# A two-layer transformer kernel: the first attention's wave handled by pairs, late values made by key and spread by DMA

### What does this kernel compute?

```python
# layer 0: attention with ternary weights and activations rounded to 8 bits
def bit_linear(x, w):                     # root-mean-square norm, quantise, product
    return act_quant(rms_norm(x)) @ weight_quant(w).T
q = bit_linear(layernorm(x), wq)          # 16 heads of 8
k, v = bit_linear(ctx, wk), bit_linear(ctx, wv)   # 8 heads, shared by two
out = softmax(q @ k.T / sqrt(8)) @ v
out = layernorm(out) * gamma + beta
x = x + tanh(g) * bit_linear(out, wo)
# layer 0: mixture of 8 experts, the best 2 of each token
gate = softmax(layernorm(x) @ router_w); w2, i2 = top_k(gate, 2)
x = x + tanh(g) * sum_e weight_e * (silu(xn @ w1[e]) @ w2[e])
# layer 1: plain cross-attention to ctx, then a feed-forward part whose
# weights are mixed per batch by a gate that is averaged over the tokens
x = x + tanh(g) * (attention1(layernorm(x), ctx) @ Wo.T + bo)
g = mean_tokens(relu(xn @ gate_w1.T + b) @ gate_w2.T + b2)
x = x + tanh(g_ffn) * ffn(xn, W1 + g.TW1, W2 + g.TW2)
```

### What was edited?

Layer 0's output norms go in three units, batches 0 and 1, 2 and 3, 4 to 7, in place of two waves, and the pieces of the first two units stand at earlier steps. The late part (4 to 7) starts behind the first routing, and its turn, its products, the second routing and the count of slots stand at other places among the experts. The values of batches 4 to 7 of layer 0 are made by key in one product of four terms, copied by ScalarE, and spread by twelve DMAs to rows that GpSimd has cleared. GpSimd's root of the queries of layer 1 stands among the scattering DMAs. In layer 1 the turn and the gate of group 1 move from the loop to behind it.

```diff
...
+
+LATE_VALUES = 2
 POST_STEP = 2 * (WB - 1) + TURN_O
+
+POSTS = [(0, 2), (2, 2), (4, 4)]
+SCALED_AT, SQUARES_AT, QUANT_AT, POST_TURN = [6, 10], [7, 11], [8, 12], [12, 13]
...
                 product(("v0", b), ring,
                         lambda p: [(p[0:CH, c * 64:(c + 1) * 64], y4[:, b, c * CH:(c + 1) * CH],
                                     w0q[:, Z_V:Z_O]) for c in range(NC)])
+
+            def late_values():
+                wait_read(pe, ("y0T", 1))
+                product("v0k", "t",
+                        lambda p: [(p[0:NK, k * 64:(k + 1) * 64], y4[:, WB + k, 0:NK], w0q[:, Z_V:Z_O])
+                                   for k in range(WB)])
...
                     open_bank(pe, key, "o", signalled=False)
                     if layer:
                         pe.wait_ge(sem(f"spread_values{b // WB}"), 16 * len(RUNS))
+                    elif b >= WB:
+                        pe.wait_ge(sem("spread_late_values"), 16 * len(RUNS) * SIDES)
                     else:
                         wait_read(pe, ("v0", b))
                 wait_read(pe, (f"S{layer}", n))
...
-                    if layer == 0 and i == POST_STEP + 6:
-                        pe.wait_ge(sem("w0q"), 3)
-                        for half in range(2):
-                            post0_half(half)
...
+            def turn_post0(u):
+                pe.wait_ge(sem("lin_post0"), u + 1)
+                first, n = POSTS[u]
+                turn(("post0T", u), "t",
+                     lambda p: [(p[:, k * TOK:(k + 1) * TOK], lin_of(first + k), 128) for k in range(n)])
+
+            def post0(u):
+                pe.wait_ge(sem("w0q"), 3)
+                wait_read(pe, ("post0T", u))
+                first, n = POSTS[u]
+                product(("post0", u), "t",
+                        lambda p: [(p[:, k * TOK:(k + 1) * TOK], linT[:, tokens(first + k)], w0q[:, Z_O:Z_ALL])
+                                   for k in range(n)])
...
-            def expert_out(n, beside):
+            def expert_out(n):
...
                                         moe2[:, n % E0, c, :], start=(c == 0), stop=(c == CK0 - 1))
-                    if k == 1:
-                        beside(n)
                 ins.then_inc(bank_full(("y", n)), 1)
...
             def beside_layer0(i):
-                if i % 2 == 0 and i // 2 + 1 < B:
+                if i == LATE_VALUES:
+                    late_values()
+                if i % 2 == 0 and i // 2 + 1 < WB:
                     context_values(i // 2 + 1, "t" if i else "o")
...
                 if i in K0_LATE:
                     keys0(K0_LATE.index(i), 1)
-                if i == POST_STEP + 5:
-                    turn_post0(0)
+                if i in POST_TURN and i > POST_TURN[0]:
+                    post0(POST_TURN.index(i) - 1)
+                if i in POST_TURN:
+                    turn_post0(POST_TURN.index(i))
+                if i == POST_TURN[1] + 1:
+                    post0(1)
                 if i == POST_STEP + 7:
+                    turn_experts_half(0)
                     values_by_key(0)
                 if i == POST_STEP + 8:
-                    turn_experts_half(0)
+                    turn_experts_half(1)
                     values_by_key(1)
-                if i == POST_STEP + 9:
-                    turn_experts_half(1)
-                    idle_products(1)
 
...
             route(0)
             for n in range(AHEAD):
                 hidden(n)
-            def beside_expert(n):
+
+            for n in range(EXPERTS):
+                expert_out(n)
                 if n == 1:
-                    turn_post0(1)
+                    turn_post0(2)
+                if n == 3:
+                    turn_experts(1)
+                if n + AHEAD < EXPERTS:
+                    hidden(n + AHEAD)
+                if n == 1:
+                    post0(2)
                 if n == 3:
                     route(1)
                 if n == 4:
                     count_slots()
-
-            for n in range(EXPERTS):
-                expert_out(n, beside_expert)
-                if n == 1:
-                    post0(1)
-                if n + AHEAD < EXPERTS:
-                    hidden(n + AHEAD)
-                if n == 2:
-                    turn_experts(1)
             turn_queries(1, 0)
...
-                    if m < BESIDE and i == step + 3:
+                    if m == 0 and i == step + 3:
                         turn_ffn(m)
-                    if m < BESIDE and i == step + 4:
+                    if m == 0 and i == step + 4:
                         ffn_gate(m)
 
             attention(1, beside_layer1)
-            idle_products(2)
+            turn_ffn(1)
+            idle_products(1)
             turn_post1(LATE + 1)
-            idle_products(2)
+            ffn_gate(1)
             post1(LATE + 1)
             idle_products(1)
             turn_ffn(BESIDE)
...
             load("tw0", tw[0][:, :, :], io["tw0"])
...
+            sp.wait_ge(sem("late_cleared"), NC)
+            wait_read(sp, "v0k")
+            for h, c, f0, f1 in RUNS:
+                for r in range(SIDES):
+                    sp.dma_start(vm0[f0 - c * CH:f1 - c * CH, WB:B, c, r, h * HD:(h + 1) * HD],
+                                 vkey0[f0 - h * NK:f1 - h * NK, :, r, h * HD:(h + 1) * HD]).then_inc(
+                                     sem("spread_late_values"), 16)
+
             sp.wait_ge(sem("constants"), 2)
...
             inverse_root(("q0", 1))
+            for c in range(NC):
+                pool.memset(vm0[:, WB:B, c, :, 0:HG * HD], 0.0).then_inc(sem("late_cleared"), 1)
+            inverse_root(("mid0", 0))
+            inverse_root(("rms0", 0))
 
             pool.wait_ge(sem("pv_done"), 7)
             for c in range(NC):
                 pool.memset(vm1[:, :, c, :, 0:HG * HD], 0.0).then_inc(sem("v1_cleared"), 1)
-            inverse_root(("mid0", 0))
-            inverse_root(("rms0", 0))
+            inverse_root(("mid0", 1))
+            inverse_root(("rms0", 1))
             for half in range(2):
                 inverse_root(("moe0", half))
-            inverse_root(("mid0", 1))
-            inverse_root(("rms0", 1))
+            inverse_root(("mid0", 2))
             routed(0)
+            inverse_root(("rms0", 2))
...
             for pick in range(2):
                 for k in range(WB):
+
+                    if pick and k == 2:
+                        inverse_root(("q1", 0))
                     pool.indirect_dma_start(
                         slots_in, bass.IndirectOffsetOnAxis(slot_u[:, pick * WB + k:pick * WB + k + 1], 0),
                         lin[:, 1, k, :], None).then_inc(sem("scattered"), 16)
-            inverse_root(("q1", 0))
             add_bias(0)
...
             def turned_context(layer, i):
-                key, n = (f"y{layer}T", i), HG
...
                     round_queries(1)
+                if i == LATE_VALUES:
+                    move("v0k", vkey0[:, :, :, :], bank("v0k")[0:NK, 0:WB * 64].rearrange(
+                        "s (b g e) -> s b g e", b=WB, g=SIDES))
...
-                if i == POST_STEP + 2:
-                    squares_post(0)
-                if i == POST_STEP + 5:
-                    turned("post0T", 0)
+                if i in SQUARES_AT:
+                    squares_post(SQUARES_AT.index(i))
+                if i in POST_TURN:
+                    turned_post0(POST_TURN.index(i))
...
                 if i == POST_STEP + 7:
+                    turned_half(0)
                     values_by_key(0)
                 if i == POST_STEP + 8:
-                    turned_half(0)
-                if i == POST_STEP + 9:
                     turned_half(1)
                     values_by_key(1)
 
             attention(0, beside_layer0)
             act.wait_ge(sem("scaled_bq"), 1)
             act.activation(spare[:, :], tg[:, 0:2], ACT.Silu)
-            squares_post(1)
             hidden(0)
+            squares_post(2)
             hidden(1)
             for n in range(EXPERTS):
+                if n == 1:
+                    turned_post0(2)
+                if n == 3:
+                    turned("moeT", 1)
                 hidden(n + AHEAD)
-                if n == 0:
-                    turned("post0T", 1)
-                if n == 2:
-                    turned("moeT", 1)
                 if n in MASKS_AT:
...
-                    if m < BESIDE and i == step + 3:
+                    if m == 0 and i == step + 3:
                         turned_group("ffnT", m)
-                    if m < BESIDE and i == step + 4:
+                    if m == 0 and i == step + 4:
                         ffn_gate(m)
 
             attention(1, beside_layer1)
+            turned_group("ffnT", 1)
             turned_group("post1T", LATE + 1, bias=bias1[:, 4:5])
+            ffn_gate(1)
             turned_group("ffnT", BESIDE)
...
-                    if layer == 0 and i == POST_STEP + 4:
-                        post_quantised(0)
```

(99 more changed lines are left out.)

### What does the profiler show before the change?

The page is one execution under the profiler, slowest core; times in us unless marked ns, Lnnn a source line. Parts: engine busy times, 40 slices in busy tenths (PEclk is TensorE's granted clock), DMA queues, the critical chain, the costliest instruction groups (busy, mean ns, idle before and its releaser), DMA issues.

```text
span 230.9 us, 5020 instructions
## 1 busy us (share of the span) xinstructions
PE 212.4 (92%) x1835; PEld 162.3 (70%) x1835; DVE 137.6 (60%) x457; ACT 111.4 (48%) x257; POOL 47.3 (20%) x76
## 2 busy tenths in 40 slices
PE   0797999999998899999999999989999998999895
PEld 0673667576677668777685996656656776899894
DVE  5688766566887788577565233647735355555311
ACT  4588385453544643247724664444344545003362
POOL 1702000023303231017640004731300112040000
PEclk9999999999999999999999999999999999999999
DMA  6999940000000232003875321100000000020011
GB/s 196 290 362 424 380 138 3 0 3 0 3 0 4 18 24 16 0 1 119 276 220 172 106 69 46 49 26 0 0 4 3 0 0 3 1 91 3 13 37 45
DMA packets 25791, 18.16 MB, mean 79 GB/s; under 512 B 11566, under 2 KB 22942, under 8 KB 25511
## 3 DMA queue, kind: packets, MB, share of 16 engines
q1 hardware_dynamic: 25255, 16.79, 24.1%
q0 software_dynamic: 512, 1.05, 1.4%
HBM read 14.24 MB, written 3.28 MB: 76 GB/s over the span
## 4 chain that ended last, share of the span: by engine, by line
PE 81%; DVE 9%; ACT 3%; DMA 3%; issue 2%; SPq 1%; POOL 0%; ACTq 0%; DVEq 0%
PE ps_s L310 19%; PE ps_a L310 17%; PE ps_o L427 10%; PE ps_t L303 8%; PE ps_t L310 8%; PE ps_o L534 7%; PE ps_o L310 4%; PE ps_t L747 3%; DMA const<-in_const 3%; PE ps_o L571 2%; DVE mx L1288 2%; PE ps_s L316 2%; DVE st L1209 1%; DVE lin L1274 1%; ACT q L938 1%
## 5 line engine op out<-in xcount | busy, mean ns | idle before, releaser
L1025 ACT ACTIVATE p<-ps_s 103x768 f32<-103x768 f32 x32 | 25.9, 811 | 33.0 <-PE ps_s L310 33.0
L1288 DVE TENSOR_REDUCE mx<-ps_a 128x8 f32<-128x616 f32 x30 | 23.9, 797 | 17.8 <-PE ps_a L310 17.5
L427 PE MATMUL ps_o<-p,vm 103*36 103x128 f32 x384 | 27.1, 277 | 0.0
L427 PEld LDWEIGHTS ps_o<-p,vm 103*36 103x36 f32 x384 | 18.9, 112 | 8.6 <-issue 7.4
L534 PEld LDWEIGHTS ps_o<-moe,p 128*128 128x128 f32 x160 | 19.4, 192 | 3.8 <-issue 3.3
L534 PE MATMUL ps_o<-moe,p 128*128 128x128 f32 x160 | 20.0, 276 | 0.0
L1188 ACT ACTIVATE q<-ps_o,mb 128x128 f32<-128x128 f32 x32 | 9.1, 368 | 21.5 <-PE ps_o L310 14.9
L854 POOL TENSOR_SCALAR nin<-mv 128x2 f32<-128x2 f32 (+2 forms) x15 | 3.2, 214 | 66.6 <-DVE mv L1212 59.9
L855 POOL TENSOR_TENSOR rstd<-nin,neghalf 128x4 f32<-128x4 f32 (+3 forms) x18 | 15.9, 881 | 1.5
L938 ACT ACTIVATE linT<-ps_t 128x128 f32<-128x128 f32 (+2 forms) x26 | 9.8, 379 | 12.5 <-PE ps_t L303 12.5
L310 PE MATMUL ps_s<-q,kblk 64*103 64x128 f32 x192 | 14.4, 282 | 0.5 <-ACT p L1025 0.5
(11 more groups left out here) (218 smaller groups left out, 422.2 us busy)
## 6 DMA issues: line engine op xcount, KB each, us to landing
tw<-in_tw SPq DMA_DIRECT2D x2, 2048.0 KB, 12.3
mw<-in_moe SPq DMA_DIRECT2D x13, 256.0 KB, 3.2
moe<-in_moe SPq DMA_DIRECT2D x2, 1024.0 KB, 9.3
slots_in<-mw SPq DMA_DIRECT2D x1, 832.0 KB, 16.5
x<-in_x SPq DMA_DIRECT2D x1, 512.0 KB, 6.0
base<-in_base SPq DMA_DIRECT2D x2, 256.0 KB, 5.4
slots_out<-mw SPq DMA_DIRECT2D x1, 512.0 KB, 18.0
slots_out<-p SPq DMA_DIRECT2D x8, 64.0 KB, 2.1
```

Source lines behind the costliest of these rows:

```text
L427: ins = pe.matmul(o[64 * r:64 * r + VW, a * TOK:(a + 1) * TOK], vm[layer][:, b, c, a, r, :], p32[0:CH, n % PRING, r, c * TOK:(c + 1) * TOK ...
L1025: act.activation(p32[0:CH, n % PRING, :, :], bank(key)[0:CH, :, 0:NC * TOK], ACT.Exp).then_inc(bank_free(key), 1)
L1288: dve.tensor_reduce(mx[:, b % 3, a, :].rearrange("t (r c) -> t r c", r=SIDES)[:, :, 32:32 + HG], bank(key)[:, :, 0:KEYS].rearrange("t r (h ...
```

### What were the times without the change?

| what | value |
|---|---|
| median of the timed runs | 231.87 us |
| profiled execution, its own time | 232.75 us |
| its span | 230.9 us |
| TensorE busy | 212.4 us (92%) |
| VectorE busy | 137.6 us (60%) |
| ScalarE busy | 111.4 us (48%) |
| GpSimd busy | 47.3 us (20%) |
| granted TensorE clock, mean | 1.00 |
| share of TensorE in the chain that ended last | 81% |

### What happened to the run time?

The kernel now needs 1.6% less time.

The changed kernel took 228.17 us (median of five runs, 227.83 to 228.78) against 231.87 us before: a ratio of 0.9836, 95% interval 0.981 to 0.9863, so 3.7 us less by the medians and 3.8 us by the ratio. The forecast was 229.2 us with a range of 227.4 to 231.3.

The account below looks back on a forecast made before the run. The prediction took TensorE to bound the kernel where the change acts. From 231.9 us it subtracted 4.7 us of savings and added 2.0 us given back, for 229.2 us, with a range of 227.4 to 231.3.

Parts of the forecast that it names:

- The late values: Layer 0's attention loop: four value-product groups (2.8 us) go, one of about 0.9 us comes; about 1.9 us less.
- The pairs: Seam to the experts: first wave's norms start a pair earlier; about 1.4 of 1.8 us idle goes, with a 0.4 us idle product.
- The tail of layer 1: Turn and gate of group 1 move from the full attention loop into waits filled by idle products; about 1.0 us less.
- given back among the experts: Experts' stage: two new TensorE waits of about 1 us each, for quantised rows and tile rows; 2.0 us lost.
- the second wave's quantised rows: Experts: second wave's chain starts behind the first routing, so TensorE may wait about 1 us for these rows.
- waiting for tile rows: After the experts: later slot count and a root between the scatters may leave a wait of about 1 us.
- the 4.3 us of slack: Tile rows: asked for at 116.94 us, landing some 2 us later, turned at 123.36 us; the spare time is all used.
- the strongest to the other side: GpSimd stands at the root, last scatters hang behind it, tile rows land 4 to 5 us late; 232.6 us.
- the two good parts: Layer 0's loop and seam: the late values (about 1.9 us) and the pairs (about 1.4 us plus 0.4).

### Why the prediction held, and which of its terms did not

The kernel took 228.17 us where 229.2 was forecast and 231.87 was measured before. The main cause of the 3.7 us is work that left TensorE's order in layer 0's loop (2.1 us in the traces), followed by a shorter wait at the seam between the loop and the experts, where TensorE's idle time fell from 1.81 to 0.56 us in windows of 8 us. From 45 to 60 us, in the loop, TensorE had been busy for 15.00 of 15.00 us. Making the values of batches 4 to 7 by key removed 24 of the 48 matmul instructions of the values and added eight; this part alone took 229.54 us, a ratio to before of 0.9876. With the 24 put back beside it the time went back to 0.9987 of before, while the same for VectorE, four multiplications of 0.35 us, left it at 0.9892. So it was TensorE's time and not VectorE's. That the wait at the seam shrank because the norms start a pair earlier is read from the traces; no kernel undid that alone.

Point by point:

- The late values were to save 1.9 us. They saved 2.1 us from the loop's second step to the first routing in the trace, 2.5 to 2.9 us by the runs; 0.35 us of that difference may be a stretch in layer 1 that is longer in the trace of before and in no other. Right in mechanism, and nearly in size: the four groups were worth 2.6 us, not 2.8, and the new one cost 0.57 us, not 0.9.
- The pairs were to save 1.4 us of idle time at the seam and an idle product of 0.4 us. With the values of batches 4 to 7 made and masked per batch as before, the rest of the change shortened the loop with its seam by 1.84 us. Right. But together with the late values it saved 3.1 to 3.5 us, where the forecast had 3.7 and the two measured apart give 4.0: the two get in each other's way, which the forecast did not see. The pairs put the first unit's scales on VectorE while GpSimd clears the values of layer 1, and TensorE's weight load then waits 0.3 to 0.7 us for shifted queries.
- The tail of layer 1 was to save 1.0 us, by moving the turn and gate of group 1 from the loop into waits behind it. This term failed in size: taking group 1 out of layer 1's loop shortens the loop by 0.84 us, but puts 0.5 us into the tail, where the turn of the last output comes 0.5 us later. The net is 0.33 us in the traces; with the move undone the kernel took 0.9849 of before, not told apart from 0.9836. The forecast had counted the moved work as if it cost nothing at its new place; that holds only where no link of the chain stands behind it.
- 2.0 us were to be given back among the experts, about 1 us waiting for the second wave's quantised rows and about 1 us waiting for tile rows. This is the term that was furthest off: the stage is 0.25 us longer in three of the four traces that have the pairs, and 0.71 us in the fourth. Both waits exist, 0.7 us for the quantised rows and 0.4 us for the tile rows in one execution, so the mechanism was read rightly, also that the 4.3 us of slack would be used: 2.3 us lie between the request of the tile rows and their first turn, where it was 6.4. Counted from the first routing, the scatters begin 2.8 us later, and the root between them holds the last two up by 2.6 us. The path that the forecast named as the strongest to the other side, tile rows 4 to 5 us late and 232.6 us, did not come about, though it was near: the rows came just in time in two traces with the new order and 0.40 us late in the third. The new order also removed a wait of 0.3 us ahead of the second routing, which the forecast did not set against the new ones. With the experts' stage in its old order the kernel took 0.984 of before, so this part of the change neither gains nor loses what these runs can tell. Why the stage is 0.25 us longer in either order is open.
- The errors have opposite signs: 0.7 us too much from the tail and 0.2 to 0.6 us too much from the two good parts together, against 1.3 to 1.7 us too much given back. That they partly cancel is luck, and it is why the time came within 1.0 us of 229.2.

That part of the loss between the two good parts comes from GpSimd's clearing is read from traces, and no kernel with the clearing moved was run. The timeline of the changed kernel around it shows GpSimd's three memsets (2.75 us from 50.61), VectorE's small scale operations, and the wait of TensorE's weight load for the shifted queries:

```profile
50.61 2.75 POOL L917 MEMSET vm<- 103x1024 f32 x3
...
52.15 0.33 DVE L1263 TENSOR_SCALAR am<-am 128x2 f32<-128x2 f32 x1
52.51 0.17 DVE L1264 RECIPROCAL am<-am 128x2 f32<-128x2 f32 x1
52.71 0.68 DVE L1265 TENSOR_SCALAR inv<-am 128x2 f32<-128x2 f32 x1
...
55.00 0.36 PEld L321 LDWEIGHTS ps_s<-q,mw 64*103 64x103 f32 x5 [0.29 <-DVE q L1336]
```

and the same in the kernel with the experts' stage as before, whose loop is the same program:

```profile
49.87 2.74 POOL L921 MEMSET vm<- 103x1024 f32 x3
...
51.40 1.23 DVE L1265 TENSOR_SCALAR am<-am 128x2 f32<-128x2 f32 x1
52.66 0.17 DVE L1266 RECIPROCAL am<-am 128x2 f32<-128x2 f32 x1
52.86 0.17 DVE L1267 TENSOR_SCALAR inv<-am 128x2 f32<-128x2 f32 x1
...
54.65 0.70 PEld L321 LDWEIGHTS ps_s<-q,mw 64*103 64x103 f32 x12 [0.68 <-DVE q L1338]
```

An operation on two elements per partition that takes 0.17 us elsewhere takes 0.33, 0.68 or 1.23 us here. The long ones end at 53.39 and 52.63 us, just where the memsets end (53.36 and 52.61 us); the 0.33 ends at 52.48 us, by the end of the second of the three (52.46 us). The 0.39 us between the two waits, 0.68 and 0.29, is as large as the difference between the two kernels in the loop with its seam (48.42 and 48.03 us). Set step by step against the kernel with the late values alone, this step costs 0.49 and 0.10 us, of 0.9 and 0.5 us lost between the two parts. The other 0.4 us, the same in both, lie at other steps and stay open.

### What carries over to other kernels?

Where one engine is busy for all of a stretch, count what leaves its order: here 2.2 us less of busy TensorE (212.4 to 210.2 us, with the late values alone) were worth 2.1 us of the loop, and putting 1.4 us of work back on VectorE cost nothing. Before work is moved from a full loop into a tail, look whether a link of the tail's chain stands behind it in that engine's order; here one did, and 0.5 of 0.84 us came back. When a forecast adds new waits for a moved chain, subtract those that the old places had, 0.3 us of 0.7 here, and give slack that is only used up a price near zero until it is gone: 4.1 us of it went here, and the wait behind it was 0.40 us in one trace and none in two.

### What did the runs show of the hardware?

In these traces VectorE's tensor_scalar from SBUF to SBUF, even on two elements per partition, runs on until a large GpSimd memset to SBUF ends: 0.17 us became up to 1.23 us. That the memset is the reason is read from the ends agreeing to 0.02 us, not from a run. Reductions from PSUM (0.80 us), the normal statistics (0.29), the scalar_tensor_tensor (0.35), a small tensor_tensor (0.15) and a reciprocal (0.17) kept their durations beside it. The Trainium skill, SBUF — State Buffer, section "SBUF: two separate sides", says that GpSimd and VectorE's two-port modes share a port pair under an exclusive lock held for the whole instruction; a tensor_scalar in such a mode, which no row here shows directly, would then wait until the memset ends. The traces agree in that each long one ends with a memset, but not in which: the 1.23 us one began at 51.40 us, during the second of three, and ran on past that one's end at 51.72 us to the end of the third, while the 0.33 us one ended with the second. The kernel before cleared the same values at the same point, from 50.25 us, but had no tensor_scalar there, so nothing waited.

The twelve DMAs that spread the late values took 10.72 us of the queue's issuing time, 0.72 to 1.08 us each, although they move only 3.1 to 9.6 KB; they are at work from 33.7 us, in the timeline of the changed kernel:

```profile
33.70 10.72 SPq L797 DMA_DIRECT2D vm<-vkey  x12
44.47 0.53 SPq L802 DMA_DIRECT2D slots_in<-mw  x1
```

The clearing of the slots stands behind them in the queue and goes out 30 us later, at 44.5 us in place of 14.3: 19.4 us until the late values are there, and 10.7 us of issuing. No wait of TensorE for it is shown; it then lands in 4.6 us, where at 14.3 us, behind the loads, it took 16.5.
